# The bias row of the folded values: made once and placed by three small transfers, in place of a one-row product in each batch

### What is the reference?

```python
x = x + jnp.tanh(g_xattn[0]) * (softmax(q @ k.T / 8) @ v @ Wo + bo)  # q = layernorm(x) @ Wq; k, v = ctx @ Wk, ctx @ Wv; 8 heads of 64
x = x + jnp.tanh(g_ffn[0]) * ffn(layernorm(x))
# bitlinear: activations rounded to 8 bits by the row's maximum, weights to -1, 0, 1 by their mean magnitude
# ffn(z) = bitlinear(relu(bitlinear(z, w_gate))**2 * bitlinear(z, w_up), w_down)
```

### What does the change do?

Once, in the start-up, ScalarE multiplies `bo` by the gate's tanh and rounds it to its high part, and VectorE subtracts for the low part. The three rows live in buffers that the loop uses only later (`centred`, `x_marked`, `probs_t`). Three transfers place them: the high part and the low part into row 104 of the last chunk of `v_sb`, and the row, repeated three times, into `v_scr` of batches 1 to 3. The one-row product goes, and the fold of the last chunk has 104 rows. The first users of the three buffers and of the placed rows get a wait. The diff, without the declarations of semaphores and of `last_row` and the latter's two memsets (`LAST_ROWS` is 104):

```diff
@@ -72,7 +72,7 @@
 def chunk_rows(c):
-    return P if c < KC - 1 else LAST_ROWS + 1
+    return P if c < KC - 1 else LAST_ROWS
 def chunk_pairs(c):
@@ -182,6 +181,9 @@
         a_slots = (folded[:, 2 * HP * DIM:2 * HP * DIM + ALL_KEYS], a_spare[:, :])
         v_slots = [x1[:, 1 + n, :] for n in range(V_OUT_RING)]
         up_homes = [home[:, :, :].rearrange("p c n -> p (c n)").bitcast(F32) for home in (w_down, w_up)]
+        bias_row = centred[0:1, :]
+        bias_high = x_marked[0:1, :].bitcast(F32R)
+        bias_low = probs_t[0:1, 0:DIM].bitcast(F32R)
         magnitudes = hq_t[:, :, :].rearrange("p c n -> p (c n)")
@@ -403,6 +407,7 @@
                         sp.wait_ge(a_stored[n], 16 * len(range((BATCH - 1) * DC)[n::A_RING]))
                     sp.dma_start(a_raw, a_scr[b]).then_inc(a_loaded, 16)
                     sp.wait_ge(v_split_done, KC * b)
+                    sp.wait_ge(bias_stored, 16)
                     for n in range(V_OUT_RING):
                         sp.wait_ge(v_stored[n], 16 * len(range((BATCH - 1) * KC)[n::V_OUT_RING]))
                     sp.dma_start(v_raw[:, 0:KC - 1, :], v_scr[b, :, 0:KC - 1, :]).then_inc(v_loaded, 16)
@@ -476,6 +481,15 @@
                     rows = chunk_rows(c)
                     sp.wait_ge(vo_taken, n + 1)
                     sp.dma_start(v_scr[b, 0:rows, c, :], v_slots[n % V_OUT_RING][0:rows, :]).then_inc(v_stored[n % V_OUT_RING], 16)
+
+                def place_bias():
+
+                    last_value_row = slice(LAST_ROWS, LAST_ROWS + 1)
+                    sp.wait_ge(bias_low_done, 1)
+                    sp.dma_start(v_sb[last_value_row, 0, KC - 1, :].bitcast(F32), bias_high.bitcast(F32)).then_inc(bias_placed, 16)
+                    sp.dma_start(v_sb[last_value_row, 1, KC - 1, :].bitcast(F32), bias_low.bitcast(F32)).then_inc(bias_placed, 16)
+                    rows = bias_row.rearrange("p (u n) -> p u n", u=1).to_broadcast([1, BATCH - 1, DIM])
+                    sp.dma_start(v_scr[1:BATCH, last_value_row, KC - 1, :].rearrange("b p n -> p b n"), rows).then_inc(bias_stored, 16)
                 start = Step(sp, 0, 0)
                 sp.dma_start(ctx_sb[:, 0, :], ctx_t[:, 0, :]).then_inc(ctx_loaded[0], 16)
@@ -506,6 +520,7 @@
                 load_xf(start, 2)
                 load_x(start, 3)
                 store_keys(1, 2)
+                place_bias()
                 load_weight(1, 0, wu_t)
                 store_keys(1, 3)
                 store_keys(2, 0)
@@ -757,6 +772,9 @@
                     nc.scalar.activation(planes_by_half, probs_halves, ACT.Copy).then_inc(probs_left, 1)
                 def join_probs(s, d):
+                    if s.opens(1 - d):
+
+                        wait(act, bias_placed, 32)
                     wait(act, probs_turned, s.turns_before(d))
                     wait(act, pt_low_done, s.before(d))
@@ -810,6 +828,10 @@
                     wait(act, x_scale_done, s.through(d))
                     wait(act, xq_done, s.before(d))
+                    if s.opens(-d):
+
+                        wait(act, bias_placed, 32)
+                        wait(act, bias_low_done, 1)
                     nc.scalar.activation(x_marked[:, :], centred[:, :], ACT.Copy, bias=ROUND,
                                          scale=x_scale[:, 0:1]).then_inc(x_marked_done, 1)
@@ -830,6 +852,13 @@
                     for q in range(HP):
                         last = nc.scalar.activation(v_t[:, q, :], value_banks[q], ACT.Copy)
                     last.then_inc(v_taken, 1)
+
+                def gate_bias():
+
+                    act.wait_ge(bo_loaded, 16)
+                    nc.scalar.activation(bias_row, bo_sb[:, :], ACT.Copy, scale=gate_tanh[0:1, 0:1]).then_inc(bias_gated, 1)
+                    act.wait_ge(bias_gated, 1)
+                    nc.scalar.activation(bias_high, bias_row, ACT.Copy).then_inc(bias_high_done, 1)
                 def find_tanh():
                     act.wait_ge(gates_spread, 1)
@@ -885,6 +914,7 @@
                 first_keys(0)
                 first_keys(1)
                 find_tanh()
+                gate_bias()
                 high_part(start, 1)
                 first_keys(2)
                 first_keys(3)
@@ -972,6 +1002,8 @@
                     wait(pe, x1_done, s.before(d))
                     wait(pe, v_split_done, s.batch_chunks(d, KC))
+                    if s.opens(-d):
+                        wait(pe, bias_placed, 32)
                     for c in range(KC):
                         rows = P if c < KC - 1 else LAST_ROWS + 1
                         for pt, v in ((pt_high, 0), (pt_high, 1), (pt_low, 0)):
@@ -1123,17 +1155,10 @@
                     else:
                         pe.wait_ge(vo_taken, n - V_RING - KC + 1)
                     rows = chunk_rows(c)
-                    keys = min(rows, ALL_KEYS - c * P)
-                    slot = value_slots[n % V_RING][0:rows, :]
                     pairs = chunk_pairs(c)
-                    if c == KC - 1:
-
-                        pe.wait_ge(bo_loaded, 16)
-                        pe.wait_ge(row_ready, 1)
-                        nc.tensor.matmul(slot, last_row[0:1, :], bo_sb[:, :], start=True, stop=False)
                     for q in pairs:
-                        last = nc.tensor.matmul(value_slots[n % V_RING][0:keys, :], v_pairs[:, q, P * c:P * c + keys],
-                                                wo_sb[:, q, :], start=(q == pairs[0] and c < KC - 1), stop=(q == pairs[-1]))
+                        last = nc.tensor.matmul(value_slots[n % V_RING][0:rows, :], v_pairs[:, q, P * c:P * c + rows],
+                                                wo_sb[:, q, :], start=(q == pairs[0]), stop=(q == pairs[-1]))
                     last.then_inc(vo_done, 1)
                 def total(m):
@@ -1287,6 +1312,9 @@
                     aggregate(mean_var2, stats2, stats2_done, s, d, aggr2_done)
                     wait(dve, x_marked_done, s.before(d))
+                    if s.opens(-d):
+
+                        wait(dve, bias_stored, 16)
                     nc.vector.tensor_scalar(centred[:, :], here, mean_var2[:, 0:1], None, ALU.subtract).then_inc(centred_done, 1)
                     nc.vector.tensor_scalar(var_eps2[:, :], mean_var2[:, 1:2], EPS, None, ALU.add).then_inc(var2_ready, 1)
@@ -1406,6 +1434,11 @@
                     nc.vector.scalar_tensor_tensor(v_sb[0:rows, 1, c, :], value_slots[c % V_RING][0:rows, :], gate_tanh[0:rows, 0:1],
                                                    v_sb[0:rows, 0, c, :].bitcast(F32), ALU.mult,
                                                    ALU.subtract).then_inc(v_split_done, 1)
+
+                def split_bias():
+
+                    dve.wait_ge(bias_high_done, 1)
+                    nc.vector.tensor_tensor(bias_low, bias_row, bias_high.bitcast(F32), ALU.subtract).then_inc(bias_low_done, 1)
                 def find_hidden_unit():
                     nc.vector.tensor_scalar(gate_q[:, :], unit[:, 0:1], 1.0 / QMAX, None, ALU.mult).then_inc(quotient_done, 1)
@@ -1494,6 +1525,7 @@
                 input_stats(start, 1)
                 top_scores(start, 0)
                 shift_scores(start, 0)
+                split_bias()
                 dve.wait_ge(tanh_done, 1)
                 first_values_low(0)
                 measure(0, 3)
```

More of the change, by code:

```diff
@@ L160, in gated_block @@
         a_spare = sb("a_spare", [P, ALL_KEYS], F32)
-        last_row = sb("last_row", [1, LAST_ROWS + 1], F32)
         head_mask = sb("head_mask", [P, 2], F32)
@@ L241, in gated_block @@
         gates_loaded, bo_loaded = sem("gates_loaded"), sem("bo_loaded")
+        bias_gated, bias_high_done, bias_low_done = sem("bias_gated"), sem("bias_high_done"), sem("bias_low_done")
+        bias_placed, bias_stored = sem("bias_placed"), sem("bias_stored")
         weight_loaded = [[sem(f"weight_loaded{m}_{p}") for p in range(PIECES)] for m in range(3)]
         weight_stage = [[sem(f"weight_stage{m}_{p}") for p in range(PIECES)] for m in range(3)]
-        ones_ready, zeros_ready, head_ready, row_ready = sem("ones_ready"), sem("zeros_ready"), sem("head_ready"), sem("row_ready")
+        ones_ready, zeros_ready, head_ready = sem("ones_ready"), sem("zeros_ready"), sem("head_ready")
         ident_zeroed, ident_ready = sem("ident_zeroed"), sem("ident_ready")
@@ L1481, in _ @@
                 last.then_inc(head_ready, 1)
-                nc.vector.memset(last_row[0:1, 0:LAST_ROWS], 0.0)
-                nc.vector.memset(last_row[0:1, LAST_ROWS:LAST_ROWS + 1], 1.0).then_inc(row_ready, 1)
                 dve.wait_ge(zeros_ready, 3)
```

### What does the profiler show before the change?

How to read it: one execution, slowest core, us unless ns; L and a number is a source line. 1 busy time by engine, 2 the same in 40 slices (tenths; PEclk the granted TensorE clock), 3 DMA queues, 4 the chain that set the end, 5 groups by cost and what they waited for, 6 DMA issues and landing times.

```text
span 1204.0 us, 18646 instructions
## 1 busy us (share of the span) xinstructions
PE 1177.5 (98%) x5793; PEld 745.0 (62%) x5859; DVE 1031.8 (86%) x2123; ACT 869.6 (72%) x928; POOL 306.5 (25%) x313
## 2 busy tenths in 40 slices
PE   9998999999999999999999999999999999999997
PEld 7655566656656666666556656656665666566653
DVE  4888888888989888888998888888899888888876
ACT  4876767767877777677877766776787777677764
POOL 3231222222442212222432222222244222222200
PEclk9999999999999999999999999999999999999999
DMA  9796445444444464344444455443444444444432
GB/s 360 249 291 159 101 99 101 114 100 98 96 107 101 107 180 109 95 104 104 100 98 100 113 149 124 105 108 94 100 109 100 98 98 116 100 98 96 98 66 58
DMA packets 286269, 144.60 MB, mean 120 GB/s; under 512 B 254510, under 2 KB 254894, under 8 KB 283685
## 3 DMA queue, kind: packets, MB, share of 16 engines
q1 hardware_dynamic: 286240, 144.32, 47.3%
q10 hardware_dynamic: 4, 0.00, 0.0%
HBM read 57.86 MB, written 24.35 MB: 68 GB/s over the span
## 4 chain that ended last, share of the span: by engine, by line
PE 83%; DVE 8%; issue 3%; ACT 3%; DMA 3%; POOL 0%; SPq 0%; DVEq 0%; ACTq 0%; POOLq 0%
PE gu_ps L1008 33%; PE o_ps L978 18%; PE s_ps L66 16%; PE y_ps L1022 15%; DVE half_max L1257 1%; DMA w_down<-in_wu_t 1%; DVE staged L1251 1%; DMA planes_t<-planes 1%; DMA staged<-in_wd_t 1%; PE gu_ps L1068 1%; PE gu_ps L1135 0%; DVE w_up L1392 0%; ACT x_marked L813 0%; ACT staged L744 0%; DVE probs L1229 0%
## 5 line engine op out<-in xcount | busy, mean ns | idle before, releaser
L1008 PE MATMUL gu_ps<-w_up,xq_t 128*128 128x512 bf16 x1024 | 242.2, 379 | 0.0
L1008 PE MATMUL gu_ps<-w_gate,xq_t 128*128 128x512 bf16 x952 | 227.6, 381 | 14.2 <-DVE staged L1251 8.6
L1022 PE MATMUL y_ps<-w_down,hq_t 128*128 128x512 bf16 x1008 | 228.0, 379 | 1.4 <-DMA hq_t<-staged 1.3
L978 PE MATMUL o_ps<-v_sb,pt_high 128*128 128x512 f32 (+1 forms) x640 | 213.9, 415 | 2.5 <-DVE pt_low L1240 2.5
L1251 DVE TENSOR_TENSOR staged<-staged,gu_ps 128x1024 f32<-128x1024 f32 x128 | 155.6, 1215 | 62.9 <-ACT staged L750 62.9
L66 PE MATMUL s_ps<-a_sb,xf_high 128*128 128x308 f32 x1024 | 187.3, 305 | 0.0
L1008 PEld LDWEIGHTS gu_ps<-w_up,xq_t 128*128 128x128 bf16 x1024 | 100.2, 98 | 121.4 <-issue 0.8
L610 POOL TENSOR_TENSOR rstd<-var_eps,neg_half 128x1 f32<-128x1 f32 x128 | 96.1, 750 | 308.2 <-DVE var_eps L1216 269.8
L1022 PEld LDWEIGHTS y_ps<-w_down,hq_t 128*128 128x128 bf16 x1008 | 98.4, 98 | 120.9 <-DMA hq_t<-staged 1.7
L787 ACT ACTIVATE staged<-staged,h_scale 128x1024 f32<-128x1024 f32 x126 | 137.9, 1141 | 46.4 <-DVE h_scale L1271 46.1
L1008 PEld LDWEIGHTS gu_ps<-w_gate,xq_t 128*128 128x128 bf16 x1016 | 94.1, 98 | 123.6 <-issue 10.4
(11 more groups left out here) (142 smaller groups left out, 1440.9 us busy)
## 6 DMA issues: line engine op xcount, KB each, us to landing
xf_sb<-in_x_feat SPq DMA_DIRECT2D x64, 256.0 KB, 2.7
x_sb<-in_x_tok SPq DMA_DIRECT2D x64, 256.0 KB, 2.9
y<-staged SPq DMA_DIRECT2D x64, 256.0 KB, 2.1
staged<-in_wg_t SPq DMA_DIRECT2D x4, 1024.0 KB, 9.4
staged<-in_wd_t SPq DMA_DIRECT2D x4, 1024.0 KB, 7.6
folded<-a_scr SPq DMA_DIRECT2D x3, 1232.0 KB, 5.9
v_scr<-x SPq DMA_DIRECT2D x12, 256.0 KB, 2.6
folded<-v_scr SPq DMA_DIRECT2D x3, 1024.0 KB, 7.7
```

The source lines that it names most:

```text
L978: last = nc.tensor.matmul(o_ps[:, :], pt[0:rows, P * c:P * (c + 1)], v_sb[0:rows, v, c, :], start=(c == 0 and pt is pt_high and v == 0), s ...
L1008: last = nc.tensor.matmul(target[:, q, :], xq_t[:, s.par(0), c, :], w[:, c, cols], start=(c == 0), stop=(c == DC - 1))
L1022: last = nc.tensor.matmul(y_ps[:, :], hq_t[:, c, :], w_down[:, c, :], start=(c == 0), stop=(c == FC - 1))
```

### What were the times without the change?

| what | value |
|---|---|
| median of three runs | 1204.14 us (1202.28 to 1205.39) |
| the profiled execution, its own time | 1205.75 us |
| its span | 1204.0 us |
| PE busy | 1177.5 us (98%) |
| DVE busy | 1031.8 us (86%) |
| ACT busy | 869.6 us (72%) |
| POOL busy | 306.5 us (25%) |
| records of the one-row product, L1133 | 8, two to a product, first 38.1, last 85.9 us |
| granted TensorE clock, 84.0 to 88.6 us | 1.00 |
| granted TensorE clock, 88.6 to 91.0 us | 0.53 |
| granted TensorE clock, 94.0 to 112.0 us | 1.00 |

### What happened to the run time?

New time over old: 0.9987, so close to no change.

The kernel after took 1201.99 us (median of 22, 1200.68 to 1203.87), the kernel before 1203.0 us in the 22 runs beside it (1201.97 to 1206.0). The ratio is 0.9987 with a 95% interval of 0.9981 to 0.9993: 1.6 us less by the ratio (0.8 to 2.3), 1.0 us by the medians.

What follows compares the result with a forecast made beforehand. TensorE, busy 98% of the span, was taken to bound the kernel; the change acts in the first 88 us. 1204.1 less 1.0 (batch 3) less 0.5 (batch 0) gave 1202.6 us, range 1200.8 to 1204.6.

Steps and rivals of the forecast that it cites:

- The additions are swallowed: Two one-row copies and a handshake, about 1.3 us on ScalarE near 21.5, and a 0.6 us VectorE subtraction vanish in waits.
- Batch 3's product comes off whole, 1.03 us: TensorE's one-row product at 85.42 us, followed by a fold, a ScalarE copy and the gate product, saves its full 1.03 us.
- Behind the gate product TensorE runs to the end almost without a gap: From the first tile's gate product at 88.67 us to the end, TensorE is busy almost without a gap.
- The half clock behind the product: Way to slower: TensorE longer at half clock after 88 us, plus 1.5 us weight delay, gives 1206 us; slower's chance 0.05.
- Batch 0's product, half of its microsecond: Product at 38.09 us: first weight total 1 us earlier, half lost to an up weight request about 1.2 us later.
- Batches 1 and 2 are worth nothing: Their 2 us save nothing, as VectorE's rounding and the down projection's weights set the pace while they fold.

### Why the prediction held in its time and not in its steps

Forecast were 1202.6 us, 1.5 us less than the 1204.1 us of the kernel before; measured were 1201.99 us and a ratio of 0.9987, 1.0 to 1.6 us less. The main cause of the gain is that the one-row products are gone: with one put back in each batch, and all additions of the change kept, the kernel took 1.0001 of the time of before, where the change alone takes 0.9987. How the gain falls to the batches is partly measured, partly open: the traces put most of it in batch 0, whose product moved the last request of weights by 0.7 to 1.2 us, and little in batch 3.

**The additions are swallowed: held.** Two one-row copies on ScalarE (0.72 and 0.63 us) lie in a stretch that took 3.25 us before and takes 3.26 now, as three short waits there (0.26, 0.47 and 0.36 us) are gone. They went in there without reaching the 1.66 us wait for weights that the forecast named. The subtraction on VectorE took 0.67 us. With the additions but all products put back the time was that of before within 1.1 us.

**Batch 3's product comes off whole, 1.03 us: failed.** This is the step that was most wrong. It followed the chain of waits of the kernel before only, on which the fold, ScalarE's copy, the gate and the up product and then the attention product stand one behind the other. Next to that chain ran another, VectorE's: scaling and rounding of down weights and then `pt_low`, which the attention product needs as well. In the trace before, `pt_low` was done at 91.63 us. With all products back and the clock full the attention product came 14.11 us behind the last weight measurement, which in the trace before would be 91.92 us. So only about 0.3 us lay between the two. In the kernel after, TensorE waits 0.82 us for `pt_low`. From ScalarE's last weight measurement to the attention product there are 13.87 us in six of the seven kernels without batch 3's product, whatever was changed upstream, and also where the last fold was cut from 512 columns to 1 (the seventh ran this stretch partly at half clock, with four products each in batches 1 and 2); with the product there are 13.90 and 14.11 us. At full clock it was worth 0.03 to 0.24 us by the traces. The times are too coarse to confirm this: with the product put back in batch 3 alone the kernel took 0.9998 of before (0.9989 to 1.0007), 1.3 us more than the kernel after, give or take 1.3.

**Behind the gate product TensorE runs to the end almost without a gap: not so.** It is busy for 98% of the span, but in the trace before it stands still for VectorE twice more, 1.82 us ahead of 105.94 us and 2.49 us ahead of the attention product at 112.05 us. These waits changed nothing in the sum, as they move along: from the first attention product to this one there are 18.55 to 18.65 us in all eleven kernels.

**The half clock behind the product: foreseen only as a danger.** The forecast had a longer stretch of half clock behind 88 us as its way to a slower kernel; that the change could take such a stretch away stood in no term. In the profiled execution of before the granted clock was 0.68, 0.50 and 0.96 in three windows of 2 us from 88 us on, right behind batch 3's product (85.42 us) and a wait of 1.2 us, and the same distance is 15.60 us: 1.7 us more than after. That one-row products bring such a stretch on was shown with more of them. With four in batches 1 and 2 each, TensorE had no gap in its records and its clock fell to the lower level, 1.2 GHz, for nearly 7 us with each of the two groups; with four in batch 0 it fell at about 42 us, right behind them; with four in batch 3 it was there from 87 to 97 us, and 4.1 us of products cost 7.8 us. That a single product does so is not shown. The stretch came behind batch 3's product in the profile of before, and not in the profiles of two other kernels that had it and the same wait of 1.2 us. A count speaks for it: of the executions whose mean clock is listed, 25 of 87 were at 0.997 or below with batch 3's product (before 16 of 65, the product put back in batch 3 alone 5 of 11, in all four 4 of 11), and 6 of 66 without it. In the kernel before those 16 took 1204.6 us in the mean, the other 49 took 1203.3. So 16 to 20% of the executions (25 or 29% less 9%) times 1.3 us, 0.2 to 0.3 us, is an estimate of what the clock gives back. The mean does not say where in an execution the clock was low.

The Trainium skill ("TensorE: Matmul & The Clock Gate", section "What's actually happening") says that the clock gate is set by how busy the array has been of late. The fall behind a wait of 1.2 us in the kernel before would agree with it, though two other traces had the same wait and no fall; with four products in batches 1 and 2 each it does not show so, as the rows have TensorE busy throughout while the clock falls. The Trainium skill ("TensorE: Matmul & The Clock Gate", section "Why this matters for your kernels") says that a matmul with 32 rows in the contraction takes as long as one with 128. The trace agrees, even for a single row: 1.03 us on the chain, and 1.05 us for the fold of 128 rows behind it.

**Batch 0's product, half of its microsecond: too little, and for a reason that did not hold.** It was to move the first total of the weights by 1 us, and half was to be lost behind the later request of an up weight piece. From ScalarE's tanh of the gates, ahead of all these products, to the request of the last down weights there are 47.4 and 47.7 us in the two kernels of the experiments with one product in batch 0, and 46.5 to 46.8 us in five without: 0.7 to 1.2 us, so little or nothing is lost up to there. With the product put back in batch 0 alone the time was 0.6 us more than after, within the interval; with four put back there it was 5.3 us more (interval 1.7), and about 4 us in two executions without a fall of the clock. So the product is worth some 0.6 to 1.0 us. The traces of the two kernels compared do not show it by themselves: they have 47.84 us before and 48.05 after for the same distance, and in the latter ScalarE waited up to 1.74 us for weights. The request of the up weight piece did come late, by 2.25 us and not 1.2, as a small transfer took 0.6 to 0.8 us to issue here and not 0.34 to 0.43. But it cost nothing: with the transfers behind that piece the same distance was 46.58 us, against 46.52 to 46.76 in four kernels with the late request, and the kernel was as fast as after (0.9987 both).

**Batches 1 and 2 are worth nothing: not settled.** With one product put back in each, TensorE's waits for ScalarE there fell from 3.1 to 1.1 us, as forecast, the 13.87 us stood, and so did the distance from the tanh to the last request of weights (46.64 us): by the trace the step held. But the ratio was 0.9994 (0.9985 to 1.0003), which holds both nothing and a microsecond.

In sum: 0.6 to 1.0 us by batch 0, 0.03 to 0.24 us by batch 3 at full clock and 0.2 to 0.3 us by the clock are 0.8 to 1.5 us, and measured were 1.0 to 1.6. The forecast had the same sum from 1.0 for batch 3 and 0.5 for batch 0. That its time held was luck in part: batch 3's term was too large by the slack that it overlooked, batch 0's was too small, and the clock was missing. How the gain is shared out stays open within the intervals of the times, by which batch 3's product could be worth more (1.3 us) and batch 0's less.

### What carries over to other kernels?

Before a piece of work on the chain of waits is booked whole, look for the next wait of the engine behind it, and for when that one's other input is ready; the shorter of the two distances is what the piece is worth. Matmuls of one row can have a price beyond their length, as four in a row had here: look at the granted clock behind them, in more than one execution, as the fall does not come each time. Where the gain is of the size of the scatter, double or quadruple the piece, and compare distances within one trace rather than times from its start: the last weight measurement stood at 75.5 to 79.8 us in kernels whose times differ by 2 us at most. A distance with a load in it can scatter as well.

### What did the runs show that was not expected?

- One-row products of 512 columns pull the granted clock to half while TensorE's records show no gap: four in a row did so in all four batches in which they stood, as the mean clock of the three kernels shows too (0.997, 0.994 and 0.9945, where the kernel after has 0.9986). In two of the eight executions with four in batch 0 the mean clock was 0.999 and 1.000, so there it seems to have stayed away.
- Issuing a transfer of 2 KB from one partition took SyncE 0.57 and 0.66 us in each trace that has them, and the repeated row of 6 KB 0.83 us (1.51 with the transfers moved). Most transfers of 256 KB to 1 MB around them took 0.33 to 0.48 us, some up to 0.65: less data was not issued faster.
- From its request to the start of its measurement the last piece of the down weights took 6.8 us with four products in batch 0, 7.1 us with the transfers moved (requested at 68.88, measured at 76.00), 7.3 us with all products back, and 7.7 to 8.8 us in the other eight. No edit explains it, and it is a swing of the size of the whole gain.
